# Feed-forward half of a decoder layer: constants waited for later, weights loaded first, last chunk's products by token tile

**Profiler page.** The page is one execution under the profiler, slowest core; times in us unless marked ns, Lnnn a source line. Parts: engine busy times, 40 slices in busy tenths (PEclk is TensorE's granted clock), DMA queues, the critical chain, the costliest instruction groups (busy, mean ns, idle before and its releaser), DMA issues. The chain is left out here.

```text
span 3368.3 us, 43523 instructions
## 1 busy us (share of the span) xinstructions
PE 3165.1 (94%) x17408; PEld 2754.0 (82%) x17408; DVE 1886.9 (56%) x2955; ACT 972.4 (29%) x1717; POOL 432.7 (13%) x254
## 2 busy tenths in 40 slices
PE   6999989999899999899995999889997999899998
PEld 6997779987799878898874887668886888688886
DVE  5227563367853578544755876577855876631111
ACT  3222223322233222321112553145512454011110
POOL 3333221200222102111110000110001000010000
PEclk9999999999999999999997999889998999999999
DMA  6666646565465564677546667857686766865552
GB/s 237 260 230 244 206 158 252 213 223 177 168 230 225 194 213 159 232 304 292 201 131 222 240 230 260 317 203 252 235 328 240 258 242 235 333 240 193 194 193 100
DMA packets 226840, 763.28 MB, mean 227 GB/s; under 512 B 18256, under 2 KB 116816, under 8 KB 175440
## 3 DMA queue, kind: packets, MB, share of 16 engines
q1 hardware_dynamic: 147024, 684.97, 55.0%
q10 hardware_dynamic: 73984, 58.73, 5.2%
q0 software_dynamic: 5632, 16.80, 1.3%
HBM read 567.47 MB, written 192.97 MB: 226 GB/s over the span
## 5 line engine op out<-in xcount | busy, mean ns | idle before, releaser
L59 PE MATMUL att_ps<-att_w,att_act_hi 128*128 128x256 f32 x2048 | 598.7, 292 | 0.0
L60 PE MATMUL att_ps<-att_w,att_act_hi 128*128 128x256 f32 x2048 | 584.0, 285 | 0.0
L61 PE MATMUL att_ps<-att_w,att_act_lo 128*128 128x256 f32 x2048 | 583.9, 285 | 0.0
L59 PE MATMUL mix_o_ps<-mix_down_w,mix_h_hi 128*128 128x512 f32 x1024 | 410.7, 401 | 58.4 <-DVE mix_h_lo L1578 46.0
L59 PE MATMUL att_ps<-att_act_hi,att_w 128*128 128x512 f32 x1024 | 407.0, 397 | 21.4 <-issue 17.6
L59 PE MATMUL mix_hy_ps<-mix_xT_hi,mix_up_w 128*128 128x512 f32 x1024 | 402.6, 393 | 9.2 <-DVE mix_xT_lo L1650 9.2
L61 PE MATMUL mix_o_ps<-mix_down_w,mix_h_lo 128*128 128x512 f32 x1024 | 405.1, 396 | 0.0
L60 PE MATMUL mix_o_ps<-mix_down_w,mix_h_hi 128*128 128x512 f32 x1024 | 404.7, 395 | 0.0
L61 PE MATMUL att_ps<-att_act_hi,att_w 128*128 128x512 f32 x1024 | 402.4, 393 | 0.0
L60 PE MATMUL att_ps<-att_act_lo,att_w 128*128 128x512 f32 x1024 | 401.6, 392 | 0.0
L61 PE MATMUL mix_hy_ps<-mix_xT_hi,mix_up_w 128*128 128x512 f32 x1024 | 400.4, 391 | 0.0
(11 more groups left out here) (200 smaller groups left out, 5035.2 us busy)
## 6 DMA issues: line engine op xcount, KB each, us to landing
mix_up_w<-w_split SPq DMA_DIRECT2D x128, 1024.0 KB, 5.1
mix_down_w<-w_split SPq DMA_DIRECT2D x64, 2048.0 KB, 7.7
att_w<-w_att SPq DMA_DIRECT2D x52, 2048.0 KB, 8.2
w_split<-attk_stage_pair SPq DMA_DIRECT2D x64, 1024.0 KB, 4.9
attk_stage_raw<-w_ffn SPq DMA_DIRECT2D x64, 512.0 KB, 9.1
w_att<-att_w SPq DMA_DIRECT2D x12, 2048.0 KB, 11.0
att_xa<-x SPq DMA_DIRECT2D x32, 512.0 KB, 4.2
both_x<-w_kvqp SPq DMA_DIRECT2D x16, 1024.0 KB, 8.1
```

What stands on the lines that cost most here:

```text
L59: pe.matmul(out, w_hi, x_hi, start=start, stop=False)
L60: pe.matmul(out, w_hi, x_lo, start=False, stop=False)
L61: return pe.matmul(out, w_lo, x_hi, start=False, stop=stop)
```

**Timings so far.**

| | before |
|---|---|
| time, median of 3 runs | 3368.94 us (3368.21 to 3373.82) |
| the profiled execution's own time | 3370.07 us |
| its span | 3368.3 us |
| TensorE busy | 3165.1 us (94%) |
| VectorE busy | 1886.9 us (56%) |
| ScalarE busy | 972.4 us (29%) |
| mean granted TensorE clock | 0.973 |
| DMA | 763.28 MB, mean 227 GB/s |

**Computes.**

```python
# x, ctx: 4 x 1024 x 1024, float32
x = x + linear_attention(layernorm(x))      # 32 heads of 32, projection with bias
x = x + wkv(w, u, k=layernorm(x), v=ctx)    # recurrence over 1024 tokens, per channel
n = layernorm(x)
scores = n @ w_r + b_r
idx = top_k(scores, 512)                    # per batch: half of the tokens
h = gelu(n[idx] @ w1 + b1)                  # 1024 -> 4096
x = x + zeros.at[idx].set(h @ w2 + b2)      # 4096 -> 1024, put back in place
```

**Patch.** The loads that open the feed-forward half are issued in another order, and the wait for all eight constants, with which ScalarE, VectorE and TensorE began, is split: TensorE waits for none, VectorE and ScalarE wait for some of them at later places of their programs. In the last chunk of the last batch the eight groups of down-products come in the order `LAST_ORDER` (c, t), the additions in the same order, and each token tile's scatter waits for that tile's second addition.

```diff
--- before.py
+++ after.py
@@ -1160,6 +1160,7 @@
         o_ps = m.ps("o_ps", [P, 4, HALF])
 
         const_in, half_set, start_set = m.sem("const_in"), m.sem("half_set"), m.sem("start_set")
+        b1_in_place, late_in = m.sem("b1_in_place"), m.sem("late_in")
 
         up_in = [m.sem(f"up_in{s}") for s in range(4)]
         down_in = [m.sem(f"down_in{c}") for c in range(2)]
@@ -1193,6 +1194,8 @@
         FIRST = -FIRST_LEAD - 2
         LAST = B * BATCH + 4
 
+        LAST_ORDER = ((0, 0), (0, 1), (0, 2), (1, 0), (1, 1), (1, 2), (0, 3), (1, 3))
+
         def ffn_at(place):
 
             return place // BATCH, place // PLACES % CH, place % PLACES
@@ -1286,23 +1289,23 @@
                     sp.wait_ge(x2_in, a * 64)
                 sp.dma_start(chosen[:], order_dram[0:SEL, :].rearrange("(p t) a -> p (t a)", p=P)).then_inc(chosen_in, 16)
 
+            load_up(0)
             sp.dma_start(w_col[:], w_in).then_inc(const_in, 16)
             sp.dma_start(u_col[:], u_in).then_inc(const_in, 16)
-            load_up(0)
-            load_up(1)
+            sp.dma_start(b1[:], b1_in).then_inc(b1_in_place, 16)
             for s in range(2):
                 load_k(16 + s)
                 load_v(16 + s)
-            sp.dma_start(tok[:], tok_in).then_inc(const_in, 16)
-            sp.dma_start(b_r[:], br_in.rearrange("(a n) -> a n", a=1).to_broadcast([P, 1])).then_inc(const_in, 16)
-            sp.dma_start(w_r[:], wr_in.rearrange("(a n) -> a n", a=1).to_broadcast([P, C])).then_inc(const_in, 16)
-            sp.dma_start(tie[:], tie_in).then_inc(const_in, 16)
-            sp.dma_start(b1[:], b1_in).then_inc(const_in, 16)
-            sp.dma_start(b2[:], b2_in.rearrange("(a n) -> a n", a=1).to_broadcast([P, C])).then_inc(const_in, 16)
-            for N in range(2, 4):
-                load_up(N)
-            for c in range(2):
-                load_down(0, c)
+            load_up(1)
+            sp.dma_start(tok[:], tok_in).then_inc(late_in, 16)
+            sp.dma_start(b_r[:], br_in.rearrange("(a n) -> a n", a=1).to_broadcast([P, 1])).then_inc(late_in, 16)
+            load_up(2)
+            load_down(0, 0)
+            sp.dma_start(b2[:], b2_in.rearrange("(a n) -> a n", a=1).to_broadcast([P, C])).then_inc(late_in, 16)
+            load_up(3)
+            sp.dma_start(w_r[:], wr_in.rearrange("(a n) -> a n", a=1).to_broadcast([P, C])).then_inc(late_in, 16)
+            sp.dma_start(tie[:], tie_in).then_inc(late_in, 16)
+            load_down(0, 1)
             for place in range(FIRST, LAST):
                 b, n, r = ffn_at(place)
                 if 0 <= b < B:
@@ -1353,15 +1356,19 @@
                     pool.indirect_dma_start(x2[:, t, :], None, x2_dram, bass.IndirectOffsetOnAxis(chosen[:, t:t + 1], 0)).then_inc(x2_in, 16)
 
             def scatter_rows(b):
-                pool.wait_ge(added, (b + 1) * CH * 8)
+                if b < B - 1:
+                    pool.wait_ge(added, (b + 1) * CH * 8)
                 pool.wait_ge(mine_set, b + 1)
                 for t in range(ST):
+                    if b == B - 1:
+                        pool.wait_ge(added, (B * CH - 1) * 8 + LAST_ORDER.index((1, t)) + 1)
                     pool.indirect_dma_start(out, bass.IndirectOffsetOnAxis(mine[:, b % 2, t:t + 1], 0), acc[:, t, :], None).then_inc(rows_stored, 16)
 
             pool.memset(minus_half[:], -0.5).then_inc(half_set, 1)
             pool.wait_ge(half_set, 1)
-            pool.wait_ge(start_set, 5)
             for place in range(FIRST, LAST):
+                if place == 2:
+                    pool.wait_ge(start_set, 5)
                 if place > 2 and place % BATCH == 2:
                     scatter_rows(place // BATCH - 1)
                 for a in range(1, B):
@@ -1448,8 +1455,10 @@
                 act.activation(xT_hi[:, :, t * P:(t + 1) * P], turn_bank(t).rearrange("p a (k t) -> p (a k) t", t=P),
                                ACT.Copy).then_inc(xt_hi, 1)
 
-            act.wait_ge(const_in, 128)
             for place in range(FIRST, LAST):
+                if place == FIRST + 6:
+                    act.wait_ge(const_in, 32)
+                    act.wait_ge(b1_in_place, 16)
                 b, n, r = ffn_at(place - 1)
                 if 0 <= b < B and r in (1, 3, 5, 7):
                     hidden(b * 32 + n * FPC + r // 2)
@@ -1560,7 +1569,8 @@
                 dve.scalar_tensor_tensor(own_v[:, V % 2, :], own_v[:, V % 2, :], -1.0, den[:], ALU.mult, ALU.mult).then_inc(y_ready, 1)
 
             def add(D):
-                b, n, c, t = D // 64, D // 8 % CH, D // 4 % 2, D % 4
+                b, n = D // 64, D // 8 % CH
+                c, t = LAST_ORDER[D % 8] if D // 8 == B * CH - 1 else (D // 4 % 2, D % 4)
                 cols = slice(c * HALF, (c + 1) * HALF)
                 dve.wait_ge(down_done, D + 1)
                 if n == 0:
@@ -1569,7 +1579,7 @@
                         dve.wait_ge(rows_stored, 64 * b)
                     dve.tensor_tensor(acc[:, t, cols], o_ps[:, t, :], x2[:, t, cols], ALU.add).then_inc(added, 1)
                 else:
-                    dve.wait_ge(added, D - 7)
+                    dve.wait_ge(added, D // 8 * 8)
                     dve.tensor_tensor(acc[:, t, cols], o_ps[:, t, :], acc[:, t, cols], ALU.add).then_inc(added, 1)
 
             def split_hidden(N):
@@ -1654,15 +1664,18 @@
                 dve.wait_ge(xn_ready, a * ST + t + 1)
                 dve.tensor_tensor(x2[:, t, :], x2[:, t, :], b2[:], ALU.add).then_inc(biased, 1)
 
-            dve.memset(top[:, 0:1], NO_PAST).then_inc(start_set, 1)
-            dve.memset(p[:, 0:1], 0.0).then_inc(start_set, 1)
-            dve.memset(q[:, 0:1], 0.0).then_inc(start_set, 1)
-            dve.wait_ge(const_in, 128)
-            dve.tensor_copy(tok_i[:], tok[:]).then_inc(start_set, 1)
-            dve.tensor_tensor(wu_col[:], w_col[:], u_col[:], ALU.add).then_inc(start_set, 1)
-            dve.wait_ge(start_set, 5)
             for place in range(FIRST, LAST):
                 b, n, r = ffn_at(place)
+                if place == FIRST + 2:
+                    dve.wait_ge(const_in, 32)
+                    dve.memset(top[:, 0:1], NO_PAST).then_inc(start_set, 1)
+                    dve.memset(p[:, 0:1], 0.0).then_inc(start_set, 1)
+                    dve.memset(q[:, 0:1], 0.0).then_inc(start_set, 1)
+                    dve.tensor_tensor(wu_col[:], w_col[:], u_col[:], ALU.add).then_inc(start_set, 1)
+                    dve.wait_ge(start_set, 4)
+                if place == 1:
+                    dve.wait_ge(late_in, 80)
+                    dve.tensor_copy(tok_i[:], tok[:]).then_inc(start_set, 1)
                 if 0 <= b < B and r in (3, 5, 7, 9):
                     split_hidden(b * 32 + n * FPC + (r - 3) // 2)
                 for D in {11: (0, 1), 12: (2, 3), 14: (4,), 15: (5,)}.get(r, ()):
@@ -1723,10 +1736,12 @@
                 mm.then_inc(up_done, 1)
 
             def down(number, c, t, tiles):
-                D = number * 8 + c * 4 + t
+                D = number * 8 + (LAST_ORDER.index((c, t)) if number == B * CH - 1 else c * 4 + t)
                 pe.wait_ge(down_in[c], (number + 1) * 16)
-                if D >= 4:
-                    pe.wait_ge(added, D - 3)
+                if number == B * CH - 1 and c == 1:
+                    pe.wait_ge(added, number * 8 + LAST_ORDER.index((0, t)) + 1)
+                elif number or c:
+                    pe.wait_ge(added, number * 8 + c * 4 + t - 3)
                 for f in tiles:
                     pe.wait_ge(h_lo_ready, number * FPC + f + 1)
                     cols = slice(f % 2 * HALF, f % 2 * HALF + HALF)
@@ -1757,7 +1772,6 @@
                     mm = pe.transpose(turn_bank(t)[:, kk // 4, kk % 4 * P:kk % 4 * P + P], xn[:, kk * P:(kk + 1) * P], ident[:])
                 mm.then_inc(tr_done, 1)
 
-            pe.wait_ge(const_in, 128)
             for place in range(FIRST, LAST):
                 b, n, r = ffn_at(place)
                 for a in range(B):
@@ -1778,10 +1792,13 @@
                     if r == 10:
                         for t in range(3):
                             down(number, 0, t, (3,))
-                    if r == 11:
+                    if r == 11 and number < B * CH - 1:
                         down(number, 0, 3, (0, 1, 2, 3))
-                    if r >= 12:
+                    if r >= 12 and number < B * CH - 1:
                         down(number, 1, r - 12, (0, 1, 2, 3))
+                    if r >= 11 and number == B * CH - 1:
+                        c, t = ((1, 0), (1, 1), (1, 2), (0, 3), (1, 3))[r - 11]
+                        down(number, c, t, (0, 1, 2, 3))
 
 
 def build(nc, x, ctxT, w_kvqp, b_p, w_decay, u_bonus, w_r, b_r, w_ffn, b1, b2, head_mask, identity, tie, token, out):
```

**Predicted.** TensorE was taken as nearly always busy (94% of the span) between hand-over and end, so gains at either end should stay. Net 15.5 us at the hand-over plus 3.5 at the end made 19 us: 3350 us, range 3345 to 3357.

**Outcome.** Run time stayed within half a per cent, down by 0.44%.

| | before | after |
|---|---|---|
| median of 7 runs each | 3369.34 us (3368.21 to 3374.01) | 3354.28 us (3350.99 to 3362.24) |
| ratio, 95% interval | | 0.9956 (0.9944 to 0.9969) |
| span of the profiled execution | 3368.3 us | 3352.5 us |
| its first half, up to the meeting of the engines | 1801.10 us | 1795.68 us |
| its feed-forward half | 1567.20 us | 1556.82 us |

The kernel is 15.1 us faster, 0.44%. Of the 15.8 us between the two spans, 5.4 lie in the first half, whose instructions are the same, and 10.4 in the feed-forward half.

The account below looks back on a forecast made before the run.

Parts of the forecast that it names:

- the gain at the opening: Hand-over to the feed-forward half: VectorE normalises without awaiting the constants, first up-product at about 1816.5, 17.5 us less.
- what comes back of it: Early feed-forward half: third unit's k queues until about 1830, VectorE loses some 5 us, 2 us reach TensorE; net 15.5.
- the 15 us of dependent work: Start of the feed-forward half: normalising, transposing and splitting before the first up-product, about 15 us.
- The tail gains 3.5 us: Kernel's end: only one scatter follows the last addition, issued 3.76 us earlier, less about 1 us for a PSUM bank.
- It could turn slower: First batch and batch change: load backlog delays VectorE, TensorE idles over 20 us, some 3371 us; chance of slower 0.02.

Follow-up runs that it names:

- The opening alone: Changed kernel with the last chunk's order and single scatter loop put back as before, only the feed-forward half's opening changed: 3358.20 us, 9.0 us faster than before.
- the tail alone: Kernel before with only the new order of the last chunk and its scatters, the feed-forward half's opening as before: 3363.99 us, ratio 0.9994.

**Why the prediction was right, and where it was off.**

The main cause of the gain: VectorE no longer stands idle for 17.20 us at the start of the feed-forward half, so that TensorE's first up-product comes 17.2 to 17.3 us after that start instead of 32.7 (32.73 - 17.30 = 15.4 us gained, of which 4.9 to 7.1 are lost again further on). The opening alone made the kernel 9.0 us faster (3358.20 against 3367.22 us), the tail alone 2.1 (3363.99 against 3366.06), and both together 12.9 and 15.1 in two sets of runs. Forecast were 3350 us, between 3345 and 3357; measured were 3354.28. The mechanisms were the right ones; two terms of the sum, the gain at the opening and above all what comes back of it, had the wrong size.

- *Normalising can begin with the half, and the first up-product then comes 17.5 us earlier.* The start was right to 0.1 us, the 17.5 were not: 15.4 (32.73 - 17.30). I took the 15 us of dependent work as fixed. But VectorE waits for w_col and u_col, two constants of the recurrence, before its third tile, and these two loads of 4 KB each, now issued behind a 1 MB weight tile, landed 4.5 and 5.8 us after issue instead of 1.5 and 1.6. VectorE stood 2.98 us for them. (With the opening changed alone it stood 1.55 us, and the first up-product came 15.87 us in.)
- *The third unit's k (an input of the next batch's recurrence) queues behind the opening loads, VectorE loses about 5 us, and 2 us reach TensorE.* This was the mis-sized term. k needed 15.6 us instead of 2.5, and was there 34.0 us after the start of the half (1829.67 - 1795.68) where about 29 had been forecast. Its scan, VectorE's first instruction on it, came 16.7 us after the first up-product (1829.67 - 1812.98) instead of 8.8 (1842.60 - 1833.83), 7.9 us late. TensorE then waited 4.20 us in one trace of the changed kernel and 2.52 in another. Behind the longer wait its granted clock was 0.50, the lower of its two levels (1.2 GHz), from 1835 to 1840, 0.83 in the mean from 1840 to 1845, and then again the higher (2.4 GHz); behind the shorter it was 0.50 from 1841 to 1843 and 1.00 from 1844 to 1846. The stretch from the first up-product to a wait that TensorE has late in the first batch of every trace lost 7.1 us (270.83 - 263.75) and 4.9 us (268.67 - 263.75), not 2: the wait was undervalued, and the half clock behind it was left out. With two late constants (w_r and tie) and the second down tile issued behind this k instead of ahead of it, k landed in 7.0 us, its scan came 8.85 us after the first up-product (1824.40 - 1815.55), there was no such wait, and the stretch took 264.02 us, as before the change; with the three loads ahead of k and all else the same it took 269.88 us.
- *The tail gains 3.5 us: the last scatter 3.76 us earlier, 1 us lost to the freeing of a bank of PSUM, where the products accumulate.* The 3.5 us came out: from the last addition to the end it is 8.99 us instead of 13.56, and the last addition comes 1.1 us later because TensorE waits for the bank, both with the tail alone and in the full change. The two parts as forecast, 3.76 and 1, give only 2.8 us, though; the rest is that from the last scatter's issue to the end it is now 8.0 us (3352.5 - 3344.48) instead of 8.8 (3368.3 - 3359.47).
- *It could turn slower, if VectorE stayed late through the first batch and TensorE idled at the batch change.* It didn't: from the wait late in batch 0 to the last addition the two traces of the changed kernel took 1259.70 and 1254.87 us, the kernel before 1257.16.

By the sizes measured the sum is 15.4 less 4.9 to 7.1 plus 3.45, that is 11.8 to 14.0 us instead of 19. The first set of medians, 15.1 us apart, and the second, 12.9, both hold this within their intervals (0.9944 to 0.9969, and 0.9954 to 0.9978). The changed kernel took 3354.28 and 3354.30 us in the two sets; it was the kernel before that differed, 3369.34 and 3367.22 us. What made the first profile look better, a first half of 1795.68 us, was chance: in another trace of the same kernel it took 1801.28.

The new order of loads, with weights first, gives nothing that these runs can measure: with the old order and the split waits the kernel took 3356.61 us, 9.5 faster than before, and the first up-product came 17.65 us after the start of the half. There VectorE stood 2.51 us for the first unit's k, behind two weight tiles, instead of 2.98 us for w_col and u_col. And VectorE's new wait of 3.30 us for the last of the late constants cost nothing that the runs show: with that wait taken out VectorE waited 7.06 us for k in one piece, and the kernel took 3355.62 us.

The Trainium skill, "DMA: Bandwidth & Descriptors", section "Queues, rings and completion order", says that on each DMA engine the descriptors of a ring are consumed in ring order. The traces agree: this k, a load of 256 KB, took 15.6 us with about 5 MB of earlier loads still to move, 7.0 us with some 3 MB of them issued behind it, and 2.5 us in the kernel before, where it was issued after the opening loads had moved. The Trainium skill, "TensorE: Matmul & The Clock Gate", section "What's actually happening", says that the array's default is the halved clock and that activity releases it; the granted 0.99 in the window in which the wait of 4.20 us began, the 0.50 behind it, and the 1.00 that followed once TensorE was busy again agree.

**What to carry to other kernels.**

Splitting a wait for all constants into waits at first use is worth the idle time it ends, but work that starts earlier also meets the loads that the idle time had hidden: look for the next small load that an engine will need, and count what stands ahead of it in the queue. What TensorE lost here by a wait of a few microseconds was the wait and what the half clock behind it cost: 7.1 us for a wait of 4.20, 4.9 us for one of 2.52. When a change is worth ten microseconds in three thousand, compare stretches of the traces that the edit can reach; an unchanged stretch shows how much is chance.

**What the runs showed of the hardware.**

The same instructions of the first half took 1795.68 to 1801.92 us in eight executions; where the difference arises is not shown. A granted clock of 0.50 after 4.20 us without matmuls, and after 2.52 us as well, and two loads of 4 KB that took 4.5 and 5.8 us behind a load of 1 MB issued within a microsecond before them, were more than I had expected.
